# A four-layer graph stack: when layer 3's peak is spread and read, when the last unit's first score is made, and which engine finishes the last batch

## The diff under test

In layer 3's plain units TensorE spreads the peak of unit cur+2 behind tile 6 instead of tile 7, and VectorE reads the peak behind its second weight tile instead of its first. Beside unit 1 of layer 3, the bound of LAST is spread behind tile 4 instead of 5, LAST's first score tile is made behind tile 6 instead of behind the whole unit, and ScalarE takes its exponential ahead of the copy of unit 1's sums. The last batch is finished by VectorE alone, straight from `ACC`, in two halves, of which the first starts when four of the eight products of the last tile are issued; each half is stored by itself. The second half of layer 1's last result moves from layer 2's unit 1 to unit 2, and GpSimd's addition of it from behind unit 1 to behind unit 3.

```diff
--- before.py
+++ after.py
@@ -147,6 +147,7 @@
         f1_rows = FA[:, :, :, :].rearrange("p b i n -> p (b i n)").bitcast(F32).rearrange("p (b n) -> p b n", b=2)
         f1_dram = nc.dram_tensor("f1_dram", [2, N], F32, kind="Internal").ap()
         neg_q = sb("neg_q", [P, 2])
+        last_recip = sb("last_recip", [P, T])
 
         adj_rows = ring[:, :, :].bitcast(I32)
         mask_row = FA[:, 0, :, :].bitcast(BF16)
@@ -225,6 +226,8 @@
         mask_copied_dve = sem("mask_copied_dve")
         self_copied = sem("self_copied")
         self_made = sem("self_made")
+        last_half = sem("last_half")
+        last_dve = sem("last_dve")
         wg_full = sem("wg_full")
         wg_copied = sem("wg_copied")
         range_dve = sem("range_dve")
@@ -576,9 +579,15 @@
             for b in range(B):
                 if b + ROWS < B:
                     f1_row(b + ROWS)
+                if b == B - 1:
+                    break
                 sp.wait_ge(x_done[3], b + 1)
                 sp.dma_start(ov[:, b], Xv[:, b]).then_inc(out_written, 16)
-            sp.wait_ge(out_written, 16 * B)
+            for half in range(2):
+                own = slice(half * T // 2, (half + 1) * T // 2)
+                sp.wait_ge(last_dve, 3 * half + 3)
+                sp.dma_start(ov[:, B - 1, own], Xv[:, B - 1, own]).then_inc(out_written, 16)
+            sp.wait_ge(out_written, 16 * (B + 1))
 
 
         @block.gpsimd
@@ -806,8 +815,6 @@
                         out_center(B - 1)
                     if cur == FIRST + 2:
                         out_scale(B - 1)
-                gat_divide(3, B - 1)
-                gat_add(3, B - 1)
 
             def channel_score(k, par):
                 b = k + 2
@@ -900,7 +907,7 @@
             def dot_layer():
                 for u in UNITS[:-2]:
                     dot_unit(u)
-                    if u is UNITS[1]:
+                    if u is UNITS[3]:
                         channel_add(B - 1)
                 gat_norm(3, 1)
                 divide(SECOND)
@@ -1327,9 +1334,11 @@
                 values(LAST)
                 squares(LAST)
 
+                weights(T * LAST["n"])
                 gat_sums(3, 1)
                 for jt in range(T):
-                    weights(T * LAST["n"] + jt)
+                    if jt > 0:
+                        weights(T * LAST["n"] + jt)
                     if jt == 2:
                         gat_columns(3, FIRST + 1)
                 gat_gain(3, FIRST)
@@ -1347,7 +1356,6 @@
                         gat_columns(3, cur + 2)
                     if by_row(3, cur + 1) and cur + 1 < B:
                         shared_weight(cur + 1)
-                gat_sums(3, B - 1)
 
             act.wait_ge(consts_dve, 3)
             gat_layer(0)
@@ -1481,9 +1489,30 @@
                 dve.wait_ge(f2_peaked, n + 1)
                 dve.sem_inc(ax_free[k], 1)
 
+            def last_batch():
+
+                for half in range(2):
+                    own = slice(half * T // 2, (half + 1) * T // 2)
+                    if half == 0:
+                        dve.wait_ge(last_half, 1)
+                    else:
+                        dve.wait_ge(pv_done, tile_of(3, B - 1) + T)
+                    sums = ACC[:, half, 0:T // 2 * (D + 1)].rearrange("p (t n) -> p t n", t=T // 2)
+                    dve.reciprocal(last_recip[:, own], sums[:, :, 0]).then_inc(last_dve, 1)
+                    dve.wait_ge(last_dve, 3 * half + 1)
+                    dve.scalar_tensor_tensor(out=tiles(below[:, :])[:, own], in0=sums[:, :, 1:D + 1], scalar=0.0,
+                                             in1=last_recip[:, own].unsqueeze(2).broadcast_to([P, T // 2, D]),
+                                             op0=ALU.max, op1=ALU.mult).then_inc(last_dve, 1)
+                    dve.wait_ge(last_dve, 3 * half + 2)
+                    dve.tensor_tensor(x_of(B - 1)[:, own], x_of(B - 1)[:, own], tiles(below[:, :])[:, own], ALU.add)\
+                        .then_inc(last_dve, 1)
+
             def gat_reciprocal(layer, b):
 
                 n = G0[layer] + b
+                if layer == 3 and b == B - 1:
+                    last_batch()
+                    return
                 if layer == 3 and b == 0:
                     dve.wait_ge(z_epi, 3 * BEFORE["n"] + 3)
                 elif layer == 3 and b == FIRST:
@@ -1688,8 +1717,8 @@
                     norms(nxt)
                 if jt == 6 and nxt:
                     bias(nxt)
-                if jt == 4 and u["n"] < 2:
-                    last_result(u["n"])
+                if jt == 4 and u["n"] in (0, 2):
+                    last_result(u["n"] // 2)
                 if jt == 6 and is_head(u, 0) and b + 1 < B:
                     ln_mean_of(2, b + 1)
                 if jt == 6 and is_head(u, 0) and b > 1:
@@ -1755,7 +1784,7 @@
                     late = late_stats(3, cur)
                     for jt in range(T):
                         gat_weights(3, cur, jt)
-                        if jt == 0 and FIRST < cur < B - 1:
+                        if jt == 1 and FIRST < cur < B - 1:
                             node_peak(3, cur + 1)
                         if jt == 0 and late is not None:
                             stat_mean(3, late)
@@ -1849,6 +1878,8 @@
                         last = pe.matmul(acc_of(t)[rows, :], ring[:, jt, t * P + c * CUT:t * P + (c + 1) * CUT],
                                          values, start=(jt == 0 and t % 4 == 0), stop=(jt == T - 1),
                                          skip_group_check=True)
+                    if layer == 3 and b == B - 1 and jt == T - 1 and t == T // 2 - 1:
+                        last.then_inc(last_half, 1)
                 last.then_inc(pv_done, 1)
 
             def gat_sums(layer, b, jt):
@@ -1947,7 +1978,7 @@
                         gat_peak(0, cur + 2)
                     if layer == 3 and jt == 2 and cur + 2 < B:
                         gat_columns(3, cur + 2)
-                    if jt == T - 1 and cur + 2 < B:
+                    if jt == (T - 2 if layer == 3 else T - 1) and cur + 2 < B:
                         spread_peak(layer, cur + 2)
                     if jt == T - 1 and cur + 3 < B:
                         turn_norm(layer, cur + 3)
@@ -1969,12 +2000,14 @@
                     gat_sums(3, 1, jt)
                     if jt == 0:
                         values(LAST)
-                    if jt == 5:
+                    if jt == 4:
                         spread_bound(LAST)
+                    if jt == 6:
+                        dots(T * LAST["n"])
 
                 for jt in range(T + LAG):
                     m = T * LAST["n"] + jt
-                    if jt < T:
+                    if 0 < jt < T:
                         dots(m)
                     if jt == T - 1:
                         gat_gain(3, FIRST)
```

## The program it belongs to

```python
# layers 0 and 3: additive attention (0 ends in elu, 3 in relu)
h = x @ W;  f1 = h @ a1;  f2 = h @ a2
e = leaky_relu(f1[:, :, None] + f2[:, None, :], 0.2), masked where adj == 0
out = act(softmax(e, axis=2) @ h)
# layer 1: softmax over the neighbours for each channel
feat = softplus(x * w0 / sqrt(2) + b0);  scores = feat * wa + ba
# layer 2: four heads, then one output unit, each softmax(h @ h.T masked by adj) @ h + bias,
# leaky_relu behind each, layernorm with gamma and beta at the end
```

## The kernel as it stood

| | |
|---|---|
| measured, median of 3 | 1868.12 us (1866.17 to 1871.86) |
| profiled execution, its own time | 1866.02 us |
| its span | 1864.1 us |
| busy share of the span | PE 97%, VectorE 89%, ScalarE 71%, GpSimd 50% |
| chain that ended last, by engine | PE 82%, POOL 8%, DVE 5%, issue 2%, ACT 2%, DMA 1% |
| from 1721 to 1850 us (129 us) | PE busy 116.67, DVE 116.03, ACT 96.23, POOL 100.19 us; granted clock 1.00 |
| from 1858.0 us to the end (6.1 us) | PE 0, DVE 0.20, ACT 0.44, POOL 2.30 us |
| one line 1452 operation, 128x1024 | 1272 ns mean |
| one line 1626 operation, 128x512 from the sums | 655 ns mean |
| one line 1677 addition to X by VectorE, 128x512 | 0.68 us |
| one line 1591 reciprocal, 128x512 | 3350 ns mean |
| pieces of spread (line 1836) in the chain of layer 3 | 0.09 to 0.11 us each |

### Profiler output for the unedited kernel

How to read it: one execution, slowest core, us unless ns; L and a number is a source line. 1 busy time by engine, 2 the same in 40 slices (tenths; PEclk the granted TensorE clock), 3 DMA queues, 4 the chain that set the end, 5 groups by cost and what they waited for, 6 DMA issues and landing times.

```text
span 1864.1 us, 91001 instructions
## 1 busy us (share of the span) xinstructions
PE 1807.2 (97%) x41672; PEld 1515.7 (81%) x41672; DVE 1660.5 (89%) x2022; ACT 1326.3 (71%) x2114; POOL 931.1 (50%) x696
## 2 busy tenths in 40 slices
PE   7998899999999999999999999999999999999897
PEld 6887799987878888787887878788787887887887
DVE  6999999768898999999899999999999999888987
ACT  4997666437777777777777777777777777764775
POOL 6888999633232434434244342434434244264975
PEclk8999999999999999999999999999999999999999
DMA  7000000012111121121121121111111211201223
GB/s 195 4 4 4 4 2 2 2 25 37 37 37 37 37 37 31 36 38 31 37 37 37 37 37 37 37 37 35 34 39 30 36 37 37 37 15 29 74 72 77
DMA packets 136816, 67.31 MB, mean 36 GB/s; under 512 B 123376, under 2 KB 123632, under 8 KB 136432
## 3 DMA queue, kind: packets, MB, share of 16 engines
q1 hardware_dynamic: 134208, 60.89, 16.0%
q10 hardware_dynamic: 2224, 0.59, 0.1%
HBM read 15.27 MB, written 4.24 MB: 10 GB/s over the span
## 4 chain that ended last, share of the span: by engine, by line
PE 82%; POOL 8%; DVE 5%; issue 2%; ACT 2%; DMA 1%; ACTq 0%; POOLq 0%; SPq 0%; DVEq 0%
PE ACC L2055 31%; PE S L2036 29%; PE S L2013 8%; PE ACC L1849 6%; PE AX L2098 3%; DVE ring L1452 2%; PE AX L2071 2%; PE AX L1826 1%; POOL above L693 1%; POOL o L685 1%; DVE ring L1616 1%; POOL V L716 1%; POOL X L705 1%; POOL X L702 1%; PE AX L1889 1%
## 5 line engine op out<-in xcount | busy, mean ns | idle before, releaser
L1616 DVE TENSOR_TENSOR ring<-ring,mask_self_t 128x1024 f32<-128x1024 f32 x640 | 862.6, 1370 | 53.7 <-ACT ring L1192 50.2
L1192 ACT ACTIVATE ring<-S,dot_bias 128x1024 f32<-128x1024 f32 x640 | 710.5, 1114 | 260.3 <-PE S L2036 206.5
L2055 PEld LDWEIGHTS ACC<-V,ring 128*64 128x64 f32 x20480 | 709.0, 138 | 108.2 <-issue 12.4
L2055 PE MATMUL ACC<-V,ring 128*64 128x65 f32 x20480 | 709.3, 222 | 0.3 <-DVE ring L1616 0.2
L2036 PE MATMUL S<-FA 128*64 128x512 f16 x5120 | 666.9, 380 | 1.0 <-ACT ring L1192 0.8
L2036 PEld LDWEIGHTS S<-FA 128*64 128x64 f16 x5120 | 266.7, 110 | 139.4 <-issue 13.3
L1452 DVE SCALAR_TENSOR_TENSOR ring<-S,pair_q,mask_t 128x1024 f32<-128x1024 f32 x244 | 299.2, 1272 | 7.6 <-ACT S L1054 3.7
L1849 PEld LDWEIGHTS ACC<-V,ring 128*64 128x64 f32 x8192 | 256.7, 140 | 57.6 <-issue 30.5
L1849 PE MATMUL ACC<-V,ring 128*64 128x65 f32 x8192 | 273.8, 226 | 29.3 <-DVE ring L1452 12.8
L876 POOL TENSOR_TENSOR EV_both<-score,recip 128x512 f32<-128x512 f32 x64 | 97.6, 1525 | 249.0 <-DVE score L1626 248.9
L2013 PE MATMUL S<-parts,mask_t 128*128 128x128 bf16 x3072 | 172.4, 219 | 2.4 <-DVE o L1593 2.3
(11 more groups left out here) (166 smaller groups left out, 2050.8 us busy)
## 6 DMA issues: line engine op xcount, KB each, us to landing
FA<-FA SPq DMA_DIRECT2D x160, 128.0 KB, 2.4
FA<-f_dram SPq DMA_DIRECT2D x12, 512.0 KB, 4.1
X<-in_x SPq DMA_DIRECT2D x16, 256.0 KB, 4.9
ring<-in_adj SPq DMA_DIRECT2D x8, 512.0 KB, 8.5
out_x<-X SPq DMA_DIRECT2D x16, 256.0 KB, 4.5
FA<-HL SPq DMA_TRANSPOSE x80, 3.1
f_dram<-f_turned SPq DMA_DIRECT2D x48, 1.0 KB
wh<-in_wh_t ACTq DMA_DIRECT2D x2, 64.0 KB, 6.6
```

The costliest lines, as they stand in the source:

```text
L1192: act.activation(ring[:, jt, :], S[jt % 2][:, :], ACT.Exp, bias=dot_bias[:, n % 2:n % 2 + 1])\
L1616: dve.tensor_tensor(ring[:, jt, :], ring[:, jt, :], mask_self_t[:, jt, :], ALU.mult)\
L2055: last = pe.matmul(acc_of(t)[rows, :], ring[:, jt, t * P + c * CUT:t * P + (c + 1) * CUT], V[:, n % 3, jt, 1:D + 2], start=(jt == 0 and t ...
```

## A guess before measuring

TensorE and VectorE were taken as nearly level in layer 3, holding each other at unit seams. Savings of 2.4, 0.4, 1.7 and 0.2 us sum to 4.7: 1868.1 - 4.7 = 1863.4 us, range 1859.0 to 1867.5.

## Measured

New time over old: 0.9963, so close to no change.

| | before | changed |
|---|---|---|
| measured, median (10 runs each, the two kernels in turn on the same chips) | 1867.74 us (1865.42 to 1871.86) | 1859.88 us (1856.41 to 1865.51) |
| ratio of the two | | 0.9963, 95% interval 0.995 to 0.9977 |
| profiled execution, its own time | 1866.02 us | 1860.47 us |
| its span | 1864.1 us | 1858.6 us |

The account below looks back on a forecast made before the run.

Parts of the forecast that it names:

- The moved result of layer 1: Layer 2: the moved piece, a reciprocal of some 1.7 us, goes between two units that are alike; 0.2 us saved.
- The end: Last batch: two halves on VectorE at about 1.1 us each, X ready near 1859.5 us; 1.7 us saved.
- The start of the last output unit: Beside layer 3's unit 1: VectorE's 1.33 us and TensorE's 0.58 us waits go, early score may wait for features; 0.4 us.
- The seams of layer 3: Between layer 3's units: VectorE's idle time goes, mostly only TensorE's lead; 0.15 to 0.25 us in 12 units, 2.4 us.
- The danger that it delays GpSimd: Layer 3: later peak read delays GpSimd's biases, 0.5 us in each of 12 units, giving 1872 us; slower by over 0.3%: 0.07.
- The issue stalls of TensorE: TensorE's issue stalls may fall otherwise after the change, by a microsecond or two either way.

## Looking back

### Why the prediction's range held, and which of its terms were wrong

The kernel before took 1867.7 us and the changed one 1859.9 (ratio 0.9963, 0.995 to 0.9977). Forecast were 1863.4 us, within 1859.0 and 1867.5: the measured time lies in the range, near its lower end, and the gain of 6.9 us by the ratio (4.3 to 9.3) is more than the 4.7 forecast. No single cause made the outcome; four separate stretches became shorter, in the two profiles by 2.3 us in layer 2, 1.5 us at the start of the last output unit of layer 2 (beside layer 3's unit 1), 2.0 us at the seams of layer 3 and 2.2 us at the end. Of the 1.5 us, 1.2 or so belong to TensorE's clock and not to the change. With layer 1's last result moved alone the kernel took 1864.2 us against 1866.1 (ratio 0.9981, 0.9971 to 0.9991), with the start of that output unit and the end alone 1865.0 against 1867.7 (0.9989, 0.998 to 0.9997), with the peak of layer 3 spread a tile earlier alone 1865.4 against 1866.1 (0.9995, not resolved), with the peak read a tile later alone 1867.3 against 1866.1 (1.0004, not resolved).

**The moved result of layer 1: the step that failed.** The prediction gave it 0.2 us, because it took layer 2's units for alike. They are not. In the unit where the second half stood, VectorE had no slack left: a reciprocal and a product of 2.17 us stood ahead of the bias for the next unit, and ScalarE waited 3.12 us for that bias. With them gone it waits 0.93 us there, and the distance between the feature transposes around them went from 15.70 to 13.32 us. One unit later, where they now stand, ScalarE waits 1.21 us for the same kind of bias, and that distance went only from 16.48 to 16.55. With this move alone the first distance was 13.32 us as well. GpSimd's addition to X, which moves too, is not the main cause: moved alone, in one execution, it brought 0.26 us. That VectorE's own 2.17 us are the rest is by subtraction, as no run moved them alone.

**The end: right, but for the store.** Forecast were 1.7 us from two halves on VectorE, with X complete 1.7 us behind TensorE; it was complete 1.67 us behind it, before 3.33. Left out of the sum was that the last store now moves half the bytes: it ended the span 2.4 us behind X, before 3.0. Together 2.2 us.

**The start of the last output unit: the forecast is near, most of what was measured is the clock.** Forecast were 0.4 us, from a wait of VectorE (1.33 us) and one of TensorE (0.58 us) that go. They went, and the early score waits 0.36 us for its features, as was allowed for. The profiles show 1.5 us, but TensorE's granted clock fell to 0.50 (1.2 GHz) in this stretch in the kernel before and not in the changed one. Runs at the same clock differ by 0.2 to 0.3 us where it stays up and by about 1.0 us where it falls (23.4 to 23.6 us with the old start, 22.5 with the new). The earlier score doesn't keep the clock up: with it and the end alone changed, the clock fell to 0.50 too. TensorE had idled 2.1 us ahead of the stretch in all eight profiles, and the clock fell in four. That an equal idle time is punished in one execution and not in another agrees with the Trainium skill, "TensorE: Matmul & The Clock Gate", section "What's actually happening", by which the gate judges activity by windows that run freely of the kernel. What stays open: the four profiles in which the clock fell were the four with GpSimd's addition of layer 1's result in its old place. Nothing in the traces links the two, 1.2 ms apart, and it may be chance.

**The seams of layer 3: the sum came right by luck.** At the seam of two units VectorE waited until TensorE had spread the peak of f2, and held TensorE up in turn; forecast were 2.4 us, from 0.2 us in each of 12 units, and 2.0 us were measured, and two errors stand behind that, which cancel. First, the gain of a unit was sized too small. The waits of VectorE went, as forecast (9.4 us to 0.2), but TensorE's loss at a plain seam was 0.39 us and not 0.15 to 0.25: the 96 products behind it took 3.41 us before and 3.02 in the changed kernel. Units without a stall went from 9.60 to between 9.1 and 9.3 us. The units behind the first five came out 4.1 us shorter in sum (3.4 in the next five, 0.7 in the last stretch), of which 0.9 us are issue stalls of TensorE (idle time for which the profile shows no cause) that happened to be fewer. Second, the sum put nothing for the later read. The danger that it delays GpSimd was named, with 0.5 us in every unit; it came, in two units, and cost 2 us: with the read behind the second weight the first five distances behind the output unit are 56.3 us (56.25 with this part alone), with the read behind the first they are 54.1 to 54.6. In one unit VectorE's operation on the variance, 8 elements a partition, came to stand beside GpSimd's mask product and took 1.92 us instead of 0.75, in the other VectorE waited 2.23 us for GpSimd's squares instead of 0.82; TensorE idled 2.47 us where it had idled 1.40, and its granted clock was 0.77 in the 7.5 us behind that. The small operation began 0.24 us behind GpSimd's and ended 0.03 us behind it. The Trainium skill, "SBUF — State Buffer", section "SBUF: two separate sides", describes a pair of ports that VectorE and GpSimd share as a lock: where VectorE's operation runs in a two-port mode, or reads two inputs from SBUF beside a GpSimd operation that reads SBUF, the one that starts first has the pair for its whole instruction and the other waits. The two ends agree with that; whether the small operation ran in such a mode no run shows.

So the change at the seams is two steps, and by the profiles only the earlier spread pays: alone it took 3.3 us off this stretch, while the later read alone left the time where it was (ratio 1.0004, 0.9995 to 1.0014). The time does not confirm the size: with the earlier spread alone the gain was 0.9 us, between a loss of 0.9 and a gain of 2.8. With the read put back and all else changed, the kernel took 1858.7 us (0.9957, 0.9944 to 0.997), not slower than the change as it stands; that it is faster was seen in the first five units (54.3 us against 56.3), but not in the whole stretch (139.9 us in both) and not in the time.

The issue stalls of TensorE in layer 3, which the prediction allowed a microsecond or two, were 6.4 to 9.9 us in these profiles with no order in it, and are most of what one profile differs from the next in this layer.

### What to carry to other kernels

Before a piece of work is called neutral because it only moves between like units, look at the row of the unit that it leaves: if another engine waits there for the busy engine's next result (here 3.12 us), the piece can be worth its whole length (2.17 us of work, 2.38 us of gain). A wait can be closed from either side, by making its result sooner or by asking for it later; the earlier result cost nothing in the profiles here, the later question pushed everything that hangs on it by a tile and lost 2 us in two units. What a seam costs TensorE is better read from how long the same products take with and without it (3.41 and 3.02 us) than from the idle time in a row (0.18 us). At the end of a kernel the chain is serial, so halves on one engine straight from the sums save both hand-overs and half of the store.

### What the hardware showed beyond the expected

- Moving one of two contending operations can hand the contention on: with GpSimd's 2.19 us addition to X gone, its next one (1.27 us) came sooner, and a weight of VectorE took 2.24 us beside it instead of 1.22.
- An operation of VectorE with 8 elements a partition took 0.75 us in one order and 1.92 us in another, each beside a product of GpSimd (2.15 and 2.13 us) and ending within 0.04 us of it.
- The last store took 1.9 us to land with 128 KB against 2.6 us with 256 KB.
- An identical start of the kernel took from 392.8 to 395.6 us in eight executions, as much as each part of the change is worth.
